# The gated graph layer: its degree term made by POOL and added by DVE, its new state turned by transposing DMAs

## The chip, the cores and the metric

The program runs on one core of a Trainium2 chip. The metric is the device time of one execution in microseconds, from the first to the last work of the core; lower is better. PE is the matrix engine, DVE the vector engine, ACT the scalar engine, POOL the GpSimd engine, and SP the engine whose queue issues the DMAs here.

## What is computed

The program runs four graph layers one after the other on 2048 nodes with 256 features: an attention layer, a layer of neighbour means, a gated layer of five steps, and a layer of hard attention. All use the same 0/1 adjacency matrix. Each layer normalises x, works, and adds its output to x. The change is in the third one.

```python
# the layer that the change touches, _L2_gnn_ref, with N = 2048 nodes, 256 features, 5 steps
Af = A.astype(prop_state.dtype)
AfT = Af.T
state = prop_state
for _ in range(N_STEPS):
    s_in = state @ in_W.T + in_b
    s_out = state @ out_W.T + out_b
    a_in = Af @ s_in
    a_out = AfT @ s_out
    a = jnp.concatenate([a_in, a_out, state], axis=-1)
    r = jax.nn.sigmoid(a @ r_W.T + r_b)
    z = jax.nn.sigmoid(a @ z_W.T + z_b)
    joined = jnp.concatenate([a_in, a_out, r * state], axis=-1)
    h_hat = jnp.tanh(joined @ h_W.T + h_b)
    state = (1.0 - z) * state + z * h_hat
out = jnp.tanh(state @ o1_W.T + o1_b) @ o2_W.T + o2_b

# around it, on x (2048 x 256) and one adjacency matrix adj (2048 x 2048)
h = jnp.maximum(_layernorm(x, axis=-1), 0.0)
x = x + _L1_gnn_ref(h, adj, ...)
h = jnp.maximum(_layernorm(x, axis=-1), 0.0)
x = x + _L2_gnn_ref(h, adj, ...)
```

## The kernel before

One block of code per layer, each with its own function per engine; the mean layer and the gated layer share a block. The order of the work on each engine is the order in which the code is written, and semaphores join the engines.

**The gated layer's data.** The state lies in SBUF in two forms, each as a high and a low f16 part: `sp_` with nodes on the partitions (16 tiles of 128 nodes, 4 blocks of 128 columns: 2 of high, 2 of low), and `st` with features on the partitions. Nodes are worked in four chunks of `CH` = 512 columns. The two adjacency forms `a_rows` and `a_cols` are fp8. The input and output weights are multiplied into the gate weights beforehand (`GatedWeights`, in the load phase), so a step is: neighbour sums X = A state and A^T state, and six gate tiles of 128 rows (0, 1 are r, 2, 3 are z, 4, 5 are h) from X, the state, and for h from r * state.

**The degree term.** The biases in_b and out_b go through the neighbour sum as well, and there give bias times degree. Before, this is a row product: `uv` holds the two bias rows, times the gate weights, at partitions 0, 1 (high part) and 32, 33 (low part); `deg_rows` holds the in and out degrees of the nodes on the same partitions (`DegreeRows`, L951 to L978, with a pattern of 34 columns). One matmul with 34 rows, L1382, opens each gate's PSUM bank.

**A step on PE** (L1429 to L1448). For each chunk j: the sums of chunk j+1 (`next_sums`, 128 matmuls L988, banks 0 to 3, one bank after the other), then the gates of chunk j (`gates`, banks 4 to 6 in turn). Gates 0 to 3 take 18 matmuls L1394 each. Gates 4 and 5 take 12 first, then, once r * state is there, 6 more each. So after the gates of chunk 2 those of chunk 3 follow at once. A gate waits until the tanh three gates earlier has read its bank (`gate_read`). `turn` transposes half a chunk of `st` by 8 PE transposes, L1421, into bank 7, and ACT's `keep` copies it to `sp_`, L1629; the turns stand in the gates of chunks 2 and 3 (`TURNS`), and those of chunk 3 in the middle of the sums of chunk 0 of the next step. `sp_` may be overwritten from the gates of chunk 2 on, since all sums of the step are done by then. At the end of a step the sums of chunk 1 follow, and these wait until ACT (L1595) and DVE (L1508) have read all four banks.

**DVE and ACT.** ACT writes the high part of the sums (L1595), DVE the low part (L1508). Per chunk, ACT does the six tanh (L1604), the high part of r * state (L1613) and of the new state (L1624). DVE does `s32` (the state in f32, L1516), p (L1522), the low part of r * state (L1526), then d, e and new (L1533, L1536, L1539) for two feature tiles, and the low part of the new state (L1543, `st_low`). After the fifth step follow the two output products (`hidden`, L1459; `output`, L1474), with parts of `hidden` placed among the last gates. POOL does nothing in this layer.

**Weights ahead of it.** In the load phase, between the transposes of the adjacency matrix, PE multiplies the weights (L1246, and L1256 for the two bias rows), DVE copies them out (L1280, L1286), and `Split` makes f16 parts of the 7 x 768 values per partition: a maximum on DVE (L463), its spread over the partitions by POOL (L481), the high part on ACT (L485), the low part on DVE (L477). The parts go to DRAM and come back ahead of the gated layer (L1034), then SP issues the biases (L1359 to L1362), for which DVE waits at L1502.

## Time and profile before

| | us |
|---|---|
| Median of 3 runs | 2038.36 (2035.95 to 2038.92) |
| Profiled execution | 2038.75 |
| Its span, first to last instruction | 2036.8 |
| PE busy | 1775.7 (87%) |
| DVE busy | 1016.5 (50%) |
| ACT busy | 844.2 (41%) |
| POOL busy | 89.0 (4%) |

The span is cut in 40 slices of 50.9 us; a digit is the busy share in tenths. Timelines give the start of a group of instructions, its length, engine, line and operation; a bracket tells the idle time of the engine just before and what ended it ("issue" is time for which nothing is named). PEld is the weight load of PE, which runs beside matmuls. A matmul's own time includes its latency, so the spacing of matmuls is read from starts. Some matmul records can be missing.

### The profile page before, as it was taken

The numbers are of one execution on the slowest core, as the hardware profiler recorded it, in microseconds if no ns is written. First come the engines' busy times: TensorE is split into PE (matmuls) and PEld (weight loads), VectorE is DVE, ScalarE is ACT, GpSimd is POOL, SyncE is SP. The second block draws the span as 40 slices with busy tenths as digits, with TensorE's granted clock in tenths as the row PEclk, the third lists the DMA queues.
The fourth block names the chain that finished last, engine by engine and source line by source line (L and its number), as shares of the span: only waits on it lengthen the run. The fifth ranks groups of instructions, "written<-read, shape, count | busy, mean of one in ns | idle before, by whom it ended". The sixth has DMA issues, their size and how long they took to land. (4 is left out here: it accounts for less than half of the span.)

```text
span 2036.8 us, 32936 instructions
## 1 busy us (share of the span) xinstructions
PE 1775.7 (87%) x13440; PEld 947.7 (47%) x13440; DVE 1016.5 (50%) x1783; ACT 844.2 (41%) x818; POOL 89.0 (4%) x33
## 2 busy tenths in 40 slices
PE   5378999699999999999999999999999857666666
PEld 4248999355444444444444444444444423333333
DVE  5779987946122212112122302221222578999998
ACT  5639985411111221112111311131111346888887
POOL 2000000000000000000000000000000000323231
PEclk9579999899999999999999999999999968999999
DMA  8421110001000000000000000000000016655555
GB/s 314 162 86 44 44 45 3 24 1 72 1 1 0 1 1 1 1 1 1 1 1 1 1 1 1 1 1 1 1 0 1 1 44 131 114 113 108 112 112 108
DMA packets 152428, 84.25 MB, mean 41 GB/s; under 512 B 138856, under 2 KB 146664, under 8 KB 148968
## 3 DMA queue, kind: packets, MB, share of 16 engines
q1 hardware_dynamic: 152304, 82.42, 15.8%
q8 instruction: 100, 1.64, 0.3%
q14 instruction: 24, 0.20, 0.0%
HBM read 36.91 MB, written 5.64 MB: 21 GB/s over the span
## 5 line engine op out<-in xcount | busy, mean ns | idle before, releaser
L988 PE MATMUL psum<-arena 128*128 128x512 fp8e4 x2816 | 615.2, 380 | 8.1 <-DVE arena L1508 7.5
L1394 PE MATMUL psum<-arena 128*128 128x512 f16 x2160 | 487.0, 380 | 0.0
L988 PEld LDWEIGHTS psum<-arena 128*128 128x128 f16 x2816 | 275.1, 98 | 339.5 <-issue 12.1
L1394 PEld LDWEIGHTS psum<-arena 128*128 128x128 f16 x2160 | 201.6, 98 | 253.7 <-issue 27.2
L1948 DVE CUSTOM_DVE_ANT_0 arena<-psum,arena 128x1024 f32<-128x1024 f32 x256 | 302.0, 1249 | 2.5 <-issue 1.2
L1508 DVE SCALAR_TENSOR_TENSOR arena<-psum,arena 128x512 f16<-128x512 f32 x80 | 55.3, 692 | 436.2 <-ACT arena L1595 436.2
L2034 ACT ACTIVATE arena<-arena 128x2048 fp8e4<-128x2048 f32 x128 | 249.1, 1993 | 45.5 <-DVE arena L1948 45.5
L1848 PE MATMUL psum<-arena 128*128 128x512 f16 x512 | 162.1, 402 | 99.9 <-DVE arena L1948 93.6
L1604 ACT ACTIVATE arena<-psum,arena,scales 128x512 f32<-128x512 f32 x120 | 93.3, 777 | 368.6 <-PE psum L1394 368.6
L689 PE MATMUL psum<-arena 128*128 128x132 f16 x2048 | 191.3, 222 | 12.9 <-DVE arena L802 7.3
L1595 ACT ACTIVATE arena<-psum 128x512 f16<-128x512 f32 x80 | 47.8, 597 | 365.0 <-PE psum L988 365.0
L689 PEld LDWEIGHTS psum<-arena 128*128 128x128 fp8e4 x2048 | 187.0, 99 | 16.3 <-issue 16.3
L694 PE MATMUL psum<-arena 128*128 128x66 f16 x2048 | 190.6, 196 | 0.7 <-issue 0.7
L694 PEld LDWEIGHTS psum<-arena 128*128 128x128 fp8e4 x2048 | 185.8, 97 | 0.9 <-issue 0.9
L928 ACT ACTIVATE arena<-arena 128x2048 fp8e4<-128x2048 f32 x88 | 167.7, 1988 | 5.8 <-PE psum L689 5.8
L1533 DVE SCALAR_TENSOR_TENSOR arena<-arena 128x512 f32<-128x512 f32 x40 | 27.5, 688 | 273.1 <-ACT arena L1604 273.1
L1848 PEld LDWEIGHTS psum<-arena 128*128 (+1 forms) x512 | 30.3, 99 | 182.2 <-DVE arena L1948 95.3
L1862 PEld LDWEIGHTS psum<-arena 128*128 128x128 fp8e4 x2048 | 80.5, 100 | 37.4 <-issue 11.0
L1862 PE MATMUL psum<-arena 128*128 128x64 f16 x2048 | 84.1, 196 | 5.7 <-DMA arena<-arena 5.7
L1988 POOL TENSOR_SCALAR arena<-arena 128x2048 f32<-128x2048 f32 x14 | 76.1, 5435 | 281.6 <-ACT arena L2025 281.6
L1522 DVE SCALAR_TENSOR_TENSOR arena<-arena 128x512 f32<-128x512 f32 x40 | 27.7, 691 | 109.7 <-ACT arena L1604 109.7
L802 DVE TENSOR_TENSOR arena<-arena 128x1024 uint32<-128x1024 uint32 x64 | 75.9, 1218 | 4.2 <-ACT arena L928 4.0
(202 smaller groups left out, 1352.9 us busy)
## 6 DMA issues: line engine op xcount, KB each, us to landing
arena<-in_adj_dram SPq DMA_DIRECT2D x16, 1024.0 KB, 5.7
arena<-s_rows_dram SPq DMA_DIRECT2D x8, 1024.0 KB, 4.9
arena<-arena SPq DMA_DIRECT2D x48, 128.0 KB, 2.3
parts_dram<-arena SPq DMA_DIRECT2D x1, 3392.0 KB, 11.5
arena<-parts_dram SPq DMA_DIRECT2D x1, 3392.0 KB, 10.9
arena<-in_L_WgT_dram SPq DMA_DIRECT2D x1, 2304.0 KB, 14.9
arena<-in_x_dram SPq DMA_DIRECT2D x1, 2048.0 KB, 10.4
arena<-arena SPq DMA_TRANSPOSE x128, 3.0
```

The costliest lines, as they stand in the source:

```text
L689: mm = nc.tensor.matmul(o, buffer[:, t * P:(t + 1) * P], fg[:, u, j, 0:2, :, :].rearrange("p a b v -> p (a b v)"), start=(j == 0 and t % 3 ...
L694: last = nc.tensor.matmul(o[:, 2 * V:4 * V], a_cols[:, j, t * P:(t + 1) * P], fg[:, u, j, 2, :, :].rearrange("p b v -> p (b v)"), start=Fa ...
L802: nc.vector.tensor_tensor(pairs32[p], pairs32[p], a_cols32[:, p, :], ALU.bitwise_and).then_inc(edge_made, 1)
L928: nc.scalar.activation(pairs[p][:, j % 2, :], s_rep[:, n % 2, :], ACT.Sigmoid, scale=STEEP, bias=small["steep_d"][:, j, n:n + 1], saturate ...
L988: mm = nc.tensor.matmul(c.psum[:, bank, :], values[:, j, k * P:(k + 1) * P], moving[b // FT][:, j, chunk * CH:(chunk + 1) * CH], start=(j ...
L1394: mm = nc.tensor.matmul(bank, mp[b][:, k, g * P:(g + 1) * P], mov, start=False, stop=(last and n == total))
L1604: nc.scalar.activation(out[:, g % FT, :], c.psum[:, GB + g % 3, :], ACT.Tanh, bias=bias[:, g:g + 1], scale=scale).then_inc(gate_read, 1)
L1848: mm = nc.tensor.matmul(c.psum[:, 2 * (m % 3) + q, :], qs[:, k % H, bass.ds((2 * i + k // H) * P, P)], ks[:, k % H, col:col + CH], start=T ...
L1862: mm = nc.tensor.matmul(c.psum[:, 6 + u, 2 * HD * h:2 * HD * (h + 1)], marks_t[:, k % 4, t // 2, :, t % 2], values[:, t, h, :, :].rearrang ...
L1948: nc.vector.tensor_tensor_reduce(scores[:, k % 4, at], c.psum[:, 2 * (m % 3):2 * (m % 3) + 2, :].rearrange("p b n -> p (b n)"), mask[:, (k ...
L1988: nc.gpsimd.tensor_scalar(mask[:, t % 2, :], mask[:, t % 2, :], bias, None, ALU.min).then_inc(mask_ready, 1)
L2034: nc.scalar.activation(marks[:, n % 4, :], scores[:, n % 4, :], ACT.Exp, bias=best[:, n % 4, 1:2], scale=-1.0, saturate=False).then_inc(ma ...
```

## The change

Three things. (1) L1382 is gone; the first of a gate's own matmuls opens the bank. `uv` becomes 12 columns in f32, one value per partition for each gate tile and direction. The two degree rows are written to DRAM and read back spread over all partitions (`deg_rows`, `deg_out`). POOL makes for each gate of each chunk a share of 128 x 512 by two tensor_scalar and one tensor_tensor, at most two ahead; DVE adds it onto the gate's PSUM bank (`degree_share`), and the tanh waits for that (`shared`) in place of PE. (2) `turn`, `keep` and `TURNS` are gone. SP issues four transposing DMAs per chunk, from `st` to `sp_`, when the sums of the step are done and the chunk's low part is there, and PE waits per chunk with its sums of chunk 0. (3) The weight parts have six rows in place of seven, and the two bias products are 24 matmuls with one column.

```diff
-PARTS_BYTES = 27136
+PARTS_BYTES = 22528
...
-            nc.vector.memset(c.pattern[:, 1:34:32], 1.0).then_inc(pattern_made, 1)
+            nc.vector.memset(c.pattern[:, 1:2], 1.0).then_inc(pattern_made, 1)
...
+        sp.dma_start(deg_dram, deg_rows[0:2, :]).then_inc(deg_stored, 16)
+
         sp.wait_ge(summed, FT * NC)
         sp.dma_start(S.weights.all, S.parts_dram).then_inc(reloaded, 16)
+        sp.wait_ge(deg_stored, 16)
+        for m, rows in enumerate((deg_rows, deg_out)):
+            sp.dma_start(rows, deg_dram[m, :].partition_broadcast(P)).then_inc(deg_spread, 16)
+        sp.wait_ge(deg_spread, 32)
...
-        self.NM = NM = (self.KT + 1) * self.G3
+        self.NM = NM = self.KT * self.G3
...
-        pe.wait_ge(self.io_made, 8)
-        for g in range(3):
-            for k in range(2 * FT):
-                mm = nc.tensor.matmul(c.psum[0:34, 4 + g, 0:D], self.io_b[:, k, :], self.wg[:, k, g * D:(g + 1) * D],
-                                      start=(k == 0), stop=(k == 2 * FT - 1))
+        for m in range(2):
+            for g in range(self.G3 // P):
+                at = self.G3 // P * m + g
+                for o in range(FT):
+                    mm = nc.tensor.matmul(c.psum[:, 4, at:at + 1], self.wg[:, FT * m + o, g * P:(g + 1) * P],
+                                          self.io_col[:, FT * m + o:FT * m + o + 1], start=(o == 0), stop=(o == FT - 1))
...
-        nc.vector.memset(self.io_b, 0.0).then_inc(self.io_zero, 1)
-        nc.vector.memset(self.uv, 0.0).then_inc(self.uv_zero, 1)
-        nc.vector.memset(self.m32t[:, self.KT, :], 0.0).then_inc(self.uv_zero, 1)
-        dve.wait_ge(self.io_zero, 1)
...
-                for at in (0, 32):
-                    nc.vector.tensor_copy(self.io_b[:, FT * m + k, at + m:at + m + 1],
-                                          self.io_col[:, FT * m + k:FT * m + k + 1]).then_inc(self.io_made, 1)
...
-        nc.vector.tensor_copy(self.m32t[0:34, self.KT, :].rearrange("p (g n) -> p g n", n=D), c.psum[0:34, 4:7, 0:D]
-                              ).then_inc(self.uv_kept, 1)
+        nc.vector.tensor_copy(self.uv[:, :], c.psum[:, 4, 0:2 * self.G3 // P]).then_inc(self.uv_kept, 1)
...
-        nc.vector.tensor_copy(self.uv[0:32, :], self.mp[0][0:32, self.KT, :]).then_inc(self.uv_set, 1)
-        nc.vector.tensor_copy(self.uv[32:64, :], self.mp[1][32:64, self.KT, :]).then_inc(self.uv_set, 1)
+        nc.vector.tensor_scalar(self.uv[:, :], self.uv[:, :], self.split.scale, None, ALU.mult).then_inc(self.uv_scaled, 1)
...
-    tr, tz, th, p32 = (c.view(F + (24 + 4 * k) * KB, [FT, CH], F32) for k in range(4))
+    tr, tz, th = (c.view(F + (24 + 4 * k) * KB, [FT, CH], F32) for k in range(3))
+    p32 = th
...
-    TURNS = ({}, {}, {1: (0, 0), 2: (0, 1), 3: (1, 0)}, {0: (1, 1), 2: (2, 0), 3: (2, 1)})
...
+        for s in range(STEPS - 1):
+            for j in range(NC):
+                sp.wait_ge(summed, CB * NC * (s + 1))
+                sp.wait_ge(st_high, FT * (NC * s + j + 1))
+                sp.wait_ge(st_low, FT * (NC * s + j + 1) + 1)
+                for k in range(2 * FT):
+                    sp.dma_start(sp_[:, 4 * j:4 * j + 4, k * P:(k + 1) * P], st[:, k, j * CH:(j + 1) * CH],
+                                 transpose=True).then_inc(sp_kept[j], 16)
...
-                total = 3 * len(kinds) + (1 if 0 in kinds else 0)
-                if 0 in kinds:
-                    nc.tensor.matmul(bank, uv[0:34, g * P:(g + 1) * P], deg_rows[0:34, j * CH:(j + 1) * CH],
-                                     start=first, stop=False)
-                    n = 1
+                total = 3 * len(kinds)
+                first = 0 in kinds
                 for k in kinds:
...
-                        mm = nc.tensor.matmul(bank, mp[b][:, k, g * P:(g + 1) * P], mov, start=False,
+                        mm = nc.tensor.matmul(bank, mp[b][:, k, g * P:(g + 1) * P], mov, start=(first and n == 1),
...
-        def turn(s, j, half):
-
-            passes(st_low, FT * (NC * s + j + 1) + 1)
-            passes(st_high, FT * (NC * s + j + 1))
-
-            passes(sp_kept, 2 * (NC * s + j) + half + 1)
-            for q in range(2):
-                t = j * (CH // P) + 2 * half + q
-                for k in range(4):
-                    mm = nc.tensor.transpose(c.bank16(TB)[:, (4 * q + k) * P:(4 * q + k + 1) * P],
-                                             st[:, k, t * P:(t + 1) * P], c.ident[:, :])
-            mm.then_inc(turned, 1)
...
-                passes(sp_kept, 2 * (NC * s + 3) + 1)
-                sums_of(0, list(range(0, 10)))
-                turn(s, 3, 0)
-                sums_of(0, [10, 11])
-                turn(s, 3, 1)
-                sums_of(0, [12, 13])
-                passes(sp_kept, 2 * NC * (s + 1) + 1)
-                sums_of(0, [14, 15])
+                for j in range(NC):
+                    passes(sp_kept[j], 16 * 2 * FT * (s + 1))
+                    sums_of(0, list(range(4 * j, 4 * j + 4)))
...
+        def degree_share(s, j, g):
+            n = GT * (NC * s + j) + g
+            dve.wait_ge(share_made, n + 1)
+            dve.wait_ge(gate_done, n + 1)
+            bank = c.psum[:, GB + g % 3, :]
+            nc.vector.tensor_tensor(bank, bank, shares[:, g % 2, :], ALU.add).then_inc(shared, 1)
...
+            for g in range(FT):
+                degree_share(s, j, g)
...
+            for g in range(FT, 2 * FT):
+                degree_share(s, j, g)
             if between:
                 between()
+            for g in range(2 * FT, 3 * FT):
+                degree_share(s, j, g)
             for k in range(FT):
...
+    def gpsimd(pool):
+        pool.wait_ge(after.deg_spread, 32)
+        for n in range(STEPS * NC * GT):
+            j, g = n // GT % NC, n % GT
+            chunk, share = slice(j * CH, (j + 1) * CH), shares[:, n % 2, :]
+            if n >= 2:
+                pool.wait_ge(shared, n - 1)
+            nc.gpsimd.tensor_scalar(share, deg_in[:, chunk], uv[:, g:g + 1], None, ALU.mult).then_inc(parts_made, 1)
+            if n:
+                pool.wait_ge(share_made, n)
+            nc.gpsimd.tensor_scalar(out_share, deg_out[:, chunk], uv[:, GT + g:GT + g + 1], None, ALU.mult
+                                    ).then_inc(parts_made, 1)
+            pool.wait_ge(parts_made, 2 * n + 2)
+            nc.gpsimd.tensor_tensor(share, share, out_share, ALU.add).then_inc(share_made, 1)
+
...
-                act.wait_ge(gate_done, GT * (NC * s + j) + g + 1)
+                act.wait_ge(shared, GT * (NC * s + j) + g + 1)
...
-        def keep(s, j, half):
-            act.wait_ge(turned, 2 * (NC * s + j) + half + 1)
-            t = j * (CH // P) + 2 * half
-            nc.scalar.activation(sp_[:, t:t + 2, :].rearrange("p t n -> p (t n)"), c.bank16(TB),
-                                 ACT.Copy).then_inc(sp_kept, 1)
-
...
-                keep(s, 3, 0)
-                keep(s, 3, 1)
```

The places in the order that this moves (in the first: a name beginning with gw_ behind "waits" stands for `sp_kept`, whose number it shares). On PE, in the loop over the steps, gates 0 to 2 of chunk 2, before:

```order
L1382 MATMUL psum<-arena 128x512 [waits r_gate_read]
L1394 MATMUL psum<-arena 128x512 x18
L1367 REGISTER_ALU
L1382 MATMUL psum<-arena 128x512 [waits r_gate_read]
L1394 MATMUL psum<-arena 128x512 x18
L1367 REGISTER_ALU
L1367 ISA [waits r_st_low,r_st_high]
L1421 MATMUL psum<-ident,arena 128x128 [waits gw_uv_zero]
L1421 MATMUL psum<-ident,arena 128x128 x7
```

A gate opens with the 34-row matmul, and from gate 1 on a turn may follow it; after the change each gate is the 18 matmuls alone. On PE, the end of a step, with the sums of the next step's chunk 0, after:

```order
L1399 MATMUL psum<-arena 128x512 [waits r_rs_low,r_rs_high]
L1399 MATMUL psum<-arena 128x512 x11
L1375 ISA
L1375 REGISTER_ALU [waits r_x_low]
L989 MATMUL psum<-arena 128x512 [waits gw_h_made]
L989 MATMUL psum<-arena 128x512 x31
L989 MATMUL psum<-arena 128x512 [waits gw_m_kept]
L989 MATMUL psum<-arena 128x512 x31
L989 MATMUL psum<-arena 128x512 [waits gw_m_made]
L989 MATMUL psum<-arena 128x512 x31
L989 MATMUL psum<-arena 128x512 [waits gw_loaded]
L989 MATMUL psum<-arena 128x512 x31
```

The sums now come in four groups of 32 matmuls, each behind the DMAs of one chunk. On DVE, the update of a chunk, from `s32` to d of the first tile, after:

```order
L1510 TENSOR_TENSOR arena<-arena 128x512
L1501 ISA
L1504 TENSOR_TENSOR psum<-psum,arena 128x512 [waits r_gate_done,r_share_made]
L1501 REGISTER_ALU
L1504 TENSOR_TENSOR psum<-psum,arena 128x512 [waits r_gate_done,r_share_made]
...
L1522 SCALAR_TENSOR_TENSOR arena<-arena 128x512 [waits r_rs_high] x2
L1501 REGISTER_ALU
L1504 TENSOR_TENSOR psum<-psum,arena 128x512 [waits r_gate_done,r_share_made] x3
L1501 REGISTER_ALU
L1504 TENSOR_TENSOR psum<-psum,arena 128x512 [waits r_gate_done,r_share_made]
L1532 REGISTER_ALU
L1533 SCALAR_TENSOR_TENSOR arena<-arena 128x512 [waits r_gate_read]
```

The six additions stand in DVE's order two ahead of p, and four ahead of d.

## Rows read from the trace of the kernel before

**Rows 1.** The page: engines over the span, and PE's busy tenths in 40 slices.
```profile
PE 1775.7 (87%) x13440; PEld 947.7 (47%) x13440; DVE 1016.5 (50%) x1783; ACT 844.2 (41%) x818; POOL 89.0 (4%) x33
PE   5378999699999999999999999999999857666666
```

**Rows 2.** A stretch of one step: from:to, length, busy per engine, granted clock, DMA.
```profile
756.00:975.00 219.00, 217.68 (x1032) 96.59 (x1032) 47.82 (x73) 46.30 (x66) 0.00 (x0) 1.00 0.00 1
```

**Rows 3.** Timeline, gates of chunk 0: start, length, engine, line, operation, idle before.
```profile
569.02 0.09 PEld L1382 LDWEIGHTS psum<-arena 34*128 34x128 f16 x1 [0.42 <-issue]
569.34 4.06 PE L1394 MATMUL psum<-arena 128*128 128x512 f16 x18
573.33 0.09 PEld L1382 LDWEIGHTS psum<-arena 34*128 34x128 f16 x1 [0.42 <-issue]
...
590.26 27.51 PEld L988 LDWEIGHTS psum<-arena 128*128 128x128 f16 x128
```

**Rows 4.** Timeline, PE's weight loads around a turn in a gate and in the sums.
```profile
675.99 0.09 PEld L1382 LDWEIGHTS psum<-arena 34*128 34x128 f16 x1 [0.42 <-issue]
...
680.75 0.09 PEld L1382 LDWEIGHTS psum<-arena 34*128 34x128 f16 x1
...
743.04 0.65 PEld L1421 LDWEIGHTS psum<-ident,arena 128*128 128x128 f16 x8
743.65 3.18 PEld L988 LDWEIGHTS psum<-arena 128*128 128x128 f16 x16
```

**Rows 5.** Timeline, the ends of chunks 2 and 3 of step 1.
```profile
698.51 0.69 DVE L1533 SCALAR_TENSOR_TENSOR arena<-arena 128x512 f32<-128x512 f32 x1 [14.56 <-ACT arena L1604]
698.88 0.09 PEld L1382 LDWEIGHTS psum<-arena 34*128 34x128 f16 x1 [0.42 <-issue]
...
702.62 1.47 DVE L1543 TENSOR_TENSOR arena<-arena 128x512 f16<-128x512 f32 x2
...
725.78 17.15 PEld L988 LDWEIGHTS psum<-arena 128*128 128x128 f16 x80
...
729.82 1.47 DVE L1543 TENSOR_TENSOR arena<-arena 128x512 f16<-128x512 f32 x2
...
756.15 27.32 PEld L988 LDWEIGHTS psum<-arena 128*128 128x128 f16 x128 [1.97 <-issue]
```

**Rows 6.** Line L1508 in the gated layer: count, busy us, mean ns.
```profile
L1508 DVE SCALAR_TENSOR_TENSOR arena<-psum,arena 128x512 f16<-128x512 f32 x73 | 50.5, 692 | 411.0 <-ACT arena L1595 411.0
```

**Rows 7.** POOL's operations (mean ns), and DVE's L1948 (min/median/max ns) of the last layer.
```profile
L1988 POOL TENSOR_SCALAR arena<-arena 128x2048 f32<-128x2048 f32 x14 | 76.1, 5435 | 281.6 <-ACT arena L2025 281.6
L191 POOL CAST arena<-arena 128x2048 fp8e4<-128x2048 int32 x5 | 9.5, 1905 | 26.5 <-DMA arena<-in_adj_dram 26.5
...
L1948 DVE CUSTOM_DVE_ANT_0 arena<-psum,arena x256: 1216/1250/1282, 1709.5 to 2025.3; 128x1024 f32<-128x1024 f32 x128
```

**Rows 8.** Line L1793, the transposing DMAs of the last layer (ns on the queue).
```profile
L1793 SPq DMA_TRANSPOSE arena<-arena x128: 1231/1232/1485, 1715.2 to 2029.3; - x128
...
DMA to landing us min/median/max: 3.0/3.0/4.9
```

**Rows 9.** Timeline, PE's first wait behind the layer's last gates.
```profile
1611.09 3.40 PE L1474 MATMUL psum<-arena 128*128 128x256 f16 x24 [1.80 <-DVE arena L1570]
```

**Rows 10.** Timeline of the load phase, the weight products; and line L629.
```profile
35.61 5.37 PE L1256 MATMUL psum<-arena 128*34 128x256 f32 x24
...
42.00 5.75 DVE L463 TENSOR_REDUCE scales<-arena 128x1 f32<-128x5376 f32 x1
...
100.01 1.86 PE L629 MATMUL psum<-arena 128*128 128x16 f32 x8 [14.22 <-DMA arena<-in_L_a_dram]
```

**Rows 11.** Timeline, and a DMA issue (KB, us to landing), ahead of the layer.
```profile
504.42 0.33 SPq L1359 DMA_DIRECT2D arena<-in_L_gbcol_dram  x1
...
529.02 0.17 DVE L1503 TENSOR_SCALAR arena<-arena 128x6 f32<-128x6 f32 x1
...
arena<-parts_dram SPq DMA_DIRECT2D x1, 3392.0 KB, 10.9
```

More of the change, by code:

```diff
@@ L1433, in step @@
                 if more or j < NC - 1:
-                    gates(s, j, {g: (lambda h=h: turn(s, *h)) for g, h in TURNS[j].items()} if more else None)
+                    gates(s, j)
                 else:
@@ L1636, in step @@
                 if more or j < NC - 1:
[L1637 removed]
+                    update(s, j)
                 else:
```

63 lines of the change are left out of this document (33 added, 30 removed).

## The prediction

> **What bounds the kernel now.** I read the page first: PE is busy 87% of the span, and from slice 11 to slice 32 of 40 its digit stands at 9 [rows 1]. That stretch is the gated layer. The stretches of one step each then show how tight it is: in the 219 us from 756 to 975, PE is busy 217.68 us, DVE 47.82, ACT 46.30, POOL 0, DMA 0, at a granted clock of 1.00 [rows 2]. A step is 219.2 us: those and the idle time. So in this layer PE's instruction stream is the time, and whatever leaves PE is worth its own duration as long as DVE, ACT, POOL and the DMAs still answer in time.  The only idle of PE in a step is 1.97 us, at its end, where the next sums wait for the last DVE residue [rows 5].
>
> **The degree matmul leaves PE.** Inside a gate the trace shows more than one matmul's worth. L1382 starts at 569.02 and again at 573.33: a gate is 4.31 us. The 18 matmuls L1394 between them span 4.06 us, of which the last one's own 0.38 is latency, so 17 intervals make 3.68 us and one makes 0.216 [rows 3]. 18 x 0.216 = 3.89, so L1382 costs 0.42, twice a matmul: PE's weight loader is idle for 0.42 us ahead of its load. The same kind of wait ahead of L988 at 590.26, where the PSUM bank changes too, leaves no idle time, so the gap belongs to the 34-row matmul and not to the semaphore waits at a gate's head, which stay [rows 3]. There are 6 in each of 20 chunks: 120 x 0.42 = **50.4 us**. The least that can go is the matmul's own interval of 0.216 (a rival, below).
>
> **The transposes leave PE and ACT.** A gate with a turn behind it lasts from 675.99 to 680.75, 4.76 us against 4.31: 0.45 for a turn of 8 transposes, since it also covers part of L1382's gap. The two turns inside the next step's sums cost 0.61 each (743.04 to 743.65) [rows 4]. Per step 6 x 0.45 + 2 x 0.61 = 3.92; four steps have them: **15.7 us**. ACT loses 32 copies, off the path: no gain.
>
> **What DVE gets.** 120 additions of a share onto a PSUM bank. The nearest row is L1508, which reads one PSUM and one SBUF operand of 512 values: 0.69 us [rows 6]. That is 4.2 us more per chunk on an engine that is busy 48 of 219 us [rows 2]. On the path it counts only where a bank must be read again: gate g waits for the tanh of gate g-3, two gate periods (7.8 us) after that gate ended; 0.69 + 0.78 fits. The tightest place is chunk 3, whose gates follow those of chunk 2 at once. Let T be the end of chunk 2's gates (698.88). Before, DVE ends the state update at T+5.2 [rows 5]. Now the addition of gate 5, from T+0.1 to T+0.8, stands ahead of it, where DVE had begun at T-0.4 [rows 5], behind the tanh of gate 4: a shift of 1.2, T+6.4. Then s32 (2 x 0.69), the first addition and its tanh: T+9.3. Gate 3 of chunk 3 needs it at T + 3 x 3.89 = T+11.7. Margin 2.4 us, cost 0. After the last chunk nothing covers the addition (PE then waits for DVE [rows 9]; the shift of 1.2 less what the hidden groups hide): **+0.9 us**.
>
> **What POOL gets.** Three operations of 512 values per gate, on an idle engine. Bounds per operation: L191 makes 2048 values in 1.905 us, so 0.48; L1988, a tensor_scalar in f32, takes 5.43 for 2048, so 1.36 [rows 7]. I take 1.36, the same operation: 3 x 1.36 and some 0.2 of semaphores make 4.3 us per share, 26 us per chunk. Chunks 0 and 1 last 27.6 (sums) + 23.3 (108 matmuls), so POOL waits there. Chunks 2 and 3 have 12 gates in 46.6 us against 10 shares of 4.3 (two are ready ahead): the last share comes up to 4 us late, at the end of chunk 3, where it lands in the cover of the next paragraph. Cost 0.
>
> **What the DMA queue gets.** Four transposes of 128 x 512 per chunk behind st_low. Those of chunks 0 to 2 are issued while gates of chunks 2 and 3 run. Chunk 3's are the ones that matter. Before, st_low of chunk 3 ends at 731.29, T'+5.5 for T' = 725.78 [rows 5]; now T'+6.7, or T'+10.7 with the late share. The transposes of the last layer, twice as large, take 1.23 us on the queue and 3.0 to land [rows 8]: 3 x 1.23 + 3.0 = 6.7, so T'+13.4 to T'+17.4. PE meanwhile sums tiles 0 to 11, 96 matmuls of 0.216 = 20.7 us. Margin 3.3 us or more: cost 0; if that cover were gone, each late us would cost 4 us over the four step ends. The 1.97 us at the step's end stays, since ACT and DVE still follow the last bank.
>
> **Start and middle.** In the load phase the weight products sit in one chain: L1256 on PE (5.4 us), a copy L1286, the maximum L463 (5.75 us), POOL, the two passes of the split over the same 5376 values, two copies [rows 10]. One row of seven is gone from the split: 5.75/7 = 0.82 for the maximum, an estimated 0.75 for each pass; the copies shrink from 768 columns to 12, an estimated 1.3 together: 3.6 in all. On PE, 24 products with one column and 128-column f32 loads take the place. L629 is such a pair at half the granted clock: 8 in 1.86 us, 0.23 each [rows 10]. 48 of them are 11.2 us at that clock, 5.6 at the full clock that this stretch has. So +0.2 to +5.8; I take 0.2, by the stretch's clock: **-3.4 us** (bounds -3.6 and +2.2). Before the gated layer SP waits for two more spreads ahead of the biases. The biases are issued at 504.42 and DVE needs them at 529.02. The two spreads are 1024 KB together, under a third of the reload that lands in 10.9, and the reload itself is a sixth smaller [rows 11]: over 20 us of cover, cost 0.
>
> **The sum.** -50.4 - 15.7 - 3.4 + 0.9 = -68.6 us. The profiled execution took 2038.75 us, 0.4 over the median: 2038.75 - 68.6 = **1970 us**.
>
> **Rivals.**
> POOL and DVE hold each other up. The trace has no POOL operation beside a DVE operation with two SBUF inputs; L1948, with one, varies by only 1216 to 1282 ns over 256 instances of which POOL runs beside a quarter [rows 7]. From T on, DVE has ten such operations ahead of the first addition (d, e, new and st_low twice, s32 twice), while POOL has six of its own. If they alternate, five of 1.36 us push in: 9.3 + 6.8 = T+16.1, and PE stands 4.4 us at gate 3 of chunk 3. Four steps make 17.6; the last step has three hidden groups of 1.3 us (six matmuls) ahead of that gate, so 0.5. At the step's end 6.7 + 6.8 + 6.7 = 20.2 is just inside 20.7, and with a late share 3.5 us outside: 0 to 14 over four. About 1990 us, between 1970 (operations of 0.48) and 2002. The Trainium skill states it as a rule ("SBUF — State Buffer", section "SBUF: two separate sides": a DVE operation with two SBUF inputs and a GpSimd operation lock the shared ports against each other for the whole instruction). It speaks against this change.
> Transposes slower. If four go one after another at 3.0 each and the share is late: 10.7 + 12 = 22.7, 2 us per step end, 1978 us.
> The change does not give the gap back. If 0.2 of the 0.42 belongs to a gate's start, PE saves 0.216 x 120 = 25.9: 1994 us. Against it: from L1394 to L988 the bank changes without a gap [rows 3].
> Slower than before: POOL becomes the bound of the layer. A chunk of PE work is 51 us now and 54.8 before, so the kernel is slower once a share takes more than 54.8/6 = 9.1 us, 3.0 per operation. At 9.2 us: 20 x (55.2 - 51) = 84 more, 2054 us. It needs 2.2 times the dearest row.
>
> **How the numbers follow.** The forecast has 0.50, POOL against DVE 0.33, slow transposes 0.06, the gap that stays 0.05, POOL as bound 0.03, anything else 0.03. Range: from 1963 (turns in the gates worth 0.61 as in the sums, 3.8 us more, and 3 us for the spread of the runs) to 1998, which takes in most of the second case. Own range of the forecast 1963 to 1977. A measurement here tells apart about 0.2%, 4 us. Faster 0.94 (all but the last two), within 0.2% 0.02, slower 0.04.
>
> **What would show it.** Right: a gate of 3.89 us between first matmuls of gates, no idle at their weight loads; steps 205.1 us apart; L1504 near 0.69 us; transposes landed before PE reaches tile 12. Wrong: PE idle ahead of gate 3 or 4 of chunk 3 with DVE named (POOL against DVE; then L1533 to L1543 also read longer than 0.69 beside POOL), idle at tile 12 with the DMA named, POOL operations above 1.36 us, or a load phase that ends later.

## The result and the profile after

| | before | after |
|---|---|---|
| median | 2038.59 us (4 runs) | 1981.56 us (4 runs, 1981.38 to 1983.90) |
| the profiled execution, its span | 2038.75, 2036.8 | 1981.70, 1979.9 |
| ratio, 95% interval | 1 | 0.9726, 0.9709 to 0.9742 |

The change saves 57.0 us. The forecast was 68.6 less, 1970 us with a range of 1963 to 1998: the direction and most of the sum hold, and 11.6 us of the saving is missing. The measured time lies above the 1963 to 1977 that the prediction gave as the forecast's own range. It stands between the forecast and the first rival (about 1990), a little nearer to the rival.

The page of the changed kernel, the engines over the span, and POOL's and PE's busy tenths [rows 1]:

```profile
PE 1714.0 (87%) x13088; PEld 932.3 (47%) x13088; DVE 1149.8 (58%) x1891; ACT 813.7 (41%) x786; POOL 654.9 (33%) x393
...
PE   5378989789999999999999999999999566666666
...
POOL 2000000000155563558155905582557200222221
```

PE has 352 instructions fewer (120 degree matmuls and 256 transposes gone, 24 more in the load phase), 61.7 us of busy time; POOL has 360 more (3 x 120) and 566 us. In some slices of the gated layer POOL's digit is 8 or 9, though it is busy a third of the span. That is the first warning: its work is not spread over a step as PE's is.

One step's stretch (from:to, length, busy of PE, its weight loads, DVE, ACT and POOL, granted clock, DMA) [rows 2]:

```profile
750.00:956.00 206.00, 203.45 (x942) 91.63 (x941) 75.06 (x96) 38.57 (x56) 113.10 (x72) 1.00 0.05 11
```

DVE went from 48 to 75 us per step and POOL from 0 to 113. The timeline of PE's weight loads in the gates of chunk 0 [rows 3]:

```profile
560.00 2.69 PEld L989 LDWEIGHTS psum<-arena 128*128 128x128 f16 x13
562.80 23.19 PEld L1399 LDWEIGHTS psum<-arena 128*128 128x128 f16 x108
586.11 3.98 PEld L989 LDWEIGHTS psum<-arena 128*128 128x128 f16 x19
```

All 108 matmuls of six gates run as one group, with no idle time at a gate's head: 23.3 us, 3.89 per gate. That much is as forecast. The waits of PE from 535 to 1372, four steps with the wait at either end (what waited, for what: us in total, times, longest):

```profile
PE psum L989 <- DVE arena L1495: 7.5, 5, 1.5
PE psum L1399 <- ACT arena L1618: 3.5, 4, 0.9
PE psum L989 <- DMA arena<-arena: 0.7, 4, 0.2
```

The first row is the old wait at a step's end (1.50 on PE, 1.97 by the loader's rows). The other two are new, once per step each: a gate that waits for a tanh, and sums that wait for the transposes. They stand in chunk 3. PE's weight loads there, from gate 0 of chunk 2 on:

```profile
687.98 11.54 PEld L1399 LDWEIGHTS psum<-arena 128*128 128x128 f16 x54
700.85 6.17 PEld L1399 LDWEIGHTS psum<-arena 128*128 128x128 f16 x30 [1.33 <-issue]
707.21 4.99 PEld L1399 LDWEIGHTS psum<-arena 128*128 128x128 f16 x24 [0.19 <-issue]
712.32 20.60 PEld L989 LDWEIGHTS psum<-arena 128*128 128x128 f16 x96
733.57 6.60 PEld L989 LDWEIGHTS psum<-arena 128*128 128x128 f16 x32 [0.65 <-issue]
742.14 2.93 PEld L989 LDWEIGHTS psum<-arena 128*128 128x128 f16 x15 [1.97 <-issue]
```

The first row holds gates 0 to 2 of chunk 3 (54 matmuls): the end of chunk 2's gates is T = 688.2. Gate 3 follows after 1.33 us of idle loader, and tile 12 (the 32 of 733.57) after 0.65. With the usual spacing of loads taken off, PE loses 1.03 and 0.35 us, 1.4 in a step. The same steps begin, by their first load behind the 1.97, at 535.36, 742.14, 948.92, 1155.69 and 1362.48: 206.78 us each, 219.19 before.

What DVE does between T and its first addition of chunk 3 [rows 5]:

```profile
688.73 0.70 DVE L1504 TENSOR_TENSOR psum<-psum,arena 128x512 f32<-128x512 f32 x1 [0.86 <-POOL arena L1600]
689.34 0.68 DVE L1533 SCALAR_TENSOR_TENSOR arena<-arena 128x512 f32<-128x512 f32 x1
690.06 0.69 DVE L1536 SCALAR_TENSOR_TENSOR arena<-arena 128x512 f32<-128x512 f32 x1
690.79 1.06 DVE L1539 SCALAR_TENSOR_TENSOR arena<-arena 128x512 f32<-128x512 f32 x1
691.77 0.68 DVE L1533 SCALAR_TENSOR_TENSOR arena<-arena 128x512 f32<-128x512 f32 x1
692.49 1.64 DVE L1536 SCALAR_TENSOR_TENSOR arena<-arena 128x512 f32<-128x512 f32 x1
694.16 1.06 DVE L1539 SCALAR_TENSOR_TENSOR arena<-arena 128x512 f32<-128x512 f32 x1
695.15 1.78 DVE L1543 TENSOR_TENSOR arena<-arena 128x512 f16<-128x512 f32 x2
696.96 2.36 DVE L1510 TENSOR_TENSOR arena<-arena 128x512 f32<-128x512 f16 x2
699.24 1.28 DVE L1504 TENSOR_TENSOR psum<-psum,arena 128x512 f32<-128x512 f32 x2
```

And POOL beside it:

```profile
688.68 1.56 POOL L1594 TENSOR_SCALAR arena<-arena,uv 128x512 f32<-128x512 f16 x1
690.22 1.96 POOL L1597 TENSOR_SCALAR arena<-arena,uv 128x512 f32<-128x512 f16 x1
692.27 1.31 POOL L1600 TENSOR_TENSOR arena<-arena 128x512 f32<-128x512 f32 x1
693.56 2.00 POOL L1594 TENSOR_SCALAR arena<-arena,uv 128x512 f32<-128x512 f16 x1
...
700.02 1.56 POOL L1594 TENSOR_SCALAR arena<-arena,uv 128x512 f32<-128x512 f16 x1 [1.26 <-DVE psum L1504]
701.56 2.63 POOL L1597 TENSOR_SCALAR arena<-arena,uv 128x512 f32<-128x512 f16 x1
...
709.96 1.56 POOL L1594 TENSOR_SCALAR arena<-arena,uv 128x512 f32<-128x512 f16 x1
711.49 1.56 POOL L1597 TENSOR_SCALAR arena<-arena,uv 128x512 f32<-128x512 f16 x1
```

Undisturbed, a share is 1.56 + 1.56 + 1.27, and shares are 4.43 us apart, against 4.3 forecast. Beside DVE's update operations of both engines are longer: POOL's products take up to 2.0 instead of 1.56 (2.63 at 701.56), and DVE's L1539 takes 1.06, the second L1536 1.64, the pairs L1543 and L1510 1.78 and 2.36, where before they took 0.69, 0.69, 1.47 and 1.29. Not every operation is longer: L1533 takes 0.68 in all its 40 instances, and the one at 689.34 lies wholly inside POOL's operation of 688.68, which keeps its 1.56. The first addition starts at T+11.0, where the prediction's sum gives T+7.8. From there DVE waits for POOL; its additions in the rest of chunk 3:

```profile
710.01 0.70 DVE L1504 TENSOR_TENSOR psum<-psum,arena 128x512 f32<-128x512 f32 x1 [3.73 <-POOL arena L1600]
...
718.86 0.70 DVE L1504 TENSOR_TENSOR psum<-psum,arena 128x512 f32<-128x512 f32 x1 [3.73 <-POOL arena L1600]
```

The last is added at T'+6.3 (T' = 712.5, the end of chunk 3's gates). The update ends at 727.05, the transposes are on the queue from 727.13 (5.12 us for four; the last starts at 730.98 and lands at 733.47), and PE has been ready for tile 12 since 733.25.

Six shares lie between the addition of 688.73 and that of 718.86, 5.0 us each instead of 4.43. Of the 3.5 us more, 2.3 are POOL's longer operations beside DVE, and 1.26 is POOL standing at 700.02 until DVE's late first addition frees a share buffer. At 4.43 each the last addition would have come at T'+2.8.

After the last step the same late share has no cover at all. PE's wait there [rows 9]:

```profile
1553.62 4.21 PE L1461 MATMUL psum<-arena 128*128 128x256 f16 x24 [5.75 <-DVE arena L1570]
```

**The books of the two traces.** Four steps: 4 x (219.19 - 206.78) = 49.6 us less. The last step with its wait, from its first load to the matmul behind the wait: before 1413.70 to 1611.09, now 1362.48 to 1553.62, 6.25 less. The layer starts 1.6 earlier (536.96 and 535.36). Behind it 0.6 is given back. Together 56.9, and the spans differ by 56.9.

### The profile page after: what moved, and what is told of

Same layout as the page of the kernel before. It is cut to its first block and busy times, and to the rows that moved or that the text cites. A ratio compares the mean times of both kernels' runs of the same rounds, so it can differ in the third digit from the quotient of the medians.

```text
span 1979.9 us, 32817 instructions
## 1 busy us (share of the span) xinstructions
PE 1714.0 (87%) x13088; PEld 932.3 (47%) x13088; DVE 1149.8 (58%) x1891; ACT 813.7 (41%) x786; POOL 654.9 (33%) x393
## 3 DMA queue, kind: packets, MB, share of 16 engines
q8 instruction: 100, 1.64, 0.3%
## 5 line engine op out<-in xcount | busy, mean ns | idle before, releaser
L1399 PE MATMUL psum<-arena 128*128 128x512 f16 x2160 | 470.0, 379 | 3.5 <-ACT arena L1618 3.5
L989 PEld LDWEIGHTS psum<-arena 128*128 128x128 f16 x2816 | 274.5, 98 | 343.0 <-issue 13.8
L1594 POOL TENSOR_SCALAR arena<-arena,uv 128x512 f32<-128x512 f16 x120 | 212.2, 1769 | 538.7 <-DVE psum L1504 465.7
L1399 PEld LDWEIGHTS psum<-arena 128*128 128x128 f16 x2160 | 210.7, 98 | 259.6 <-issue 6.1
L1855 PE MATMUL psum<-arena 128*128 128x512 f16 x512 | 162.4, 403 | 99.5 <-DVE arena L1955 93.1
L1504 DVE TENSOR_TENSOR psum<-psum,arena 128x512 f32<-128x512 f32 x120 | 83.1, 696 | 272.1 <-PE psum L1399 201.3
L1597 POOL TENSOR_SCALAR arena<-arena,uv 128x512 f32<-128x512 f16 x120 | 204.9, 1707 | 0.0
L690 PEld LDWEIGHTS psum<-arena 128*128 128x128 fp8e4 x2048 | 186.5, 99 | 16.7 <-issue 16.7
L695 PEld LDWEIGHTS psum<-arena 128*128 128x128 fp8e4 x2048 | 185.5, 97 | 2.1 <-issue 2.1
L1600 POOL TENSOR_TENSOR arena<-arena 128x512 f32<-128x512 f32 x120 | 153.6, 1280 | 10.0
```

The lines of the kernel that those rows point to most:

```text
L690: mm = nc.tensor.matmul(o, buffer[:, t * P:(t + 1) * P], fg[:, u, j, 0:2, :, :].rearrange("p a b v -> p (a b v)"), start=(j == 0 and t % 3 ...
L695: last = nc.tensor.matmul(o[:, 2 * V:4 * V], a_cols[:, j, t * P:(t + 1) * P], fg[:, u, j, 2, :, :].rearrange("p b v -> p (b v)"), start=Fa ...
L989: mm = nc.tensor.matmul(c.psum[:, bank, :], values[:, j, k * P:(k + 1) * P], moving[b // FT][:, j, chunk * CH:(chunk + 1) * CH], start=(j ...
L1399: mm = nc.tensor.matmul(bank, mp[b][:, k, g * P:(g + 1) * P], mov, start=(first and n == 1), stop=(last and n == total))
L1594: nc.gpsimd.tensor_scalar(share, deg_in[:, chunk], uv[:, g:g + 1], None, ALU.mult).then_inc(parts_made, 1)
L1597: nc.gpsimd.tensor_scalar(out_share, deg_out[:, chunk], uv[:, GT + g:GT + g + 1], None, ALU.mult).then_inc(parts_made, 1)
```

## The experiments

Each is timed against the kernel before on its own chip, where that has a median of 2036.9 to 2037.5 us. "Step" is the distance of the steps' first loads; it does not depend on the load phase. The theory: PE's instructions were costed rightly, and what is missing comes from POOL, by two ways, longer DVE operations beside it and shares that come late. The rivals: the removed PE work is worth less than said; or the addition on DVE itself, or the transposes, cost it.

| run | median us | ratio (95%) | step us | wait after the last step, us |
|---|---|---|---|---|
| before | 2036.9 to 2037.5 | 1 | 219.19 | 1.80 |
| after, once more (e10) | 1981.65 | 0.9731 (0.9717 to 0.9744) | 206.84 | 5.80 |
| e1 degree part alone | 2002.80 | 0.9834 (0.9818 to 0.9851) | 212.01 | 5.77 |
| e2 transposes alone | 2021.77 | 0.9924 (0.9907 to 0.9940) | 215.61 | 1.81 |
| e5 no degree term | 1972.10 | 0.9679 (0.9663 to 0.9695) | 205.41 | 1.80 |
| e3 POOL idle | 1973.97 | 0.9689 (0.9673 to 0.9705) | 205.41 | 2.84 |
| e4 DVE makes the products | 1972.64 | 0.9682 (0.9666 to 0.9698) | 205.41 | 3.86 |
| e11 the same, once more | 1973.11 | 0.9689 (0.9676 to 0.9703) | 205.41 | 3.86 |
| e7 three share buffers | 1975.55 | 0.9702 (0.9685 to 0.9718) | 206.34 | 2.84 |
| e9 POOL's third operation with one input | 1985.55 | 0.9748 (0.9728 to 0.9767) | 207.43 | 7.23 |
| e8 four POOL operations | 2064.59 | 1.0132 (1.0115 to 1.0149) | 223.14 to 224.38 | 13.95 |
| e6 a 128-row matmul for the 34-row one | 2010.76 | 0.9868 (0.9853 to 0.9883) | 214.16 | 1.80 |

**The two halves apart.** e1 is the changed kernel with the turns back on PE and ACT:

```
+                    gates(s, j, {g: (lambda h=h: turn(s, *h)) for g, h in TURNS[j].items()} if more else None)
-                for j in range(NC):
-                    passes(sp_kept[j], 16 * 2 * FT * (s + 1))
-                    sums_of(0, list(range(4 * j, 4 * j + 4)))
+                sums_of(0, list(range(0, 10)))
+                turn(s, 3, 0)
```

> The changed kernel with the 8 PE transposes and ACT's copies back, so only the degree part of the change. Theory (PE's time adds up; a turn behind a gate without the 34-row matmul costs its full 0.61): against the changed kernel 32 x 0.61 = 19.5 us more, less the stalls at gate 3 of chunk 3 (4 x 1.0) and at the step's end (4 x 0.35), since PE's gates are longer: 1981.6 + 19.5 - 5 = 1996 us. Rival (a turn costs 0.45 in a gate, as in the prediction's sum): 24 x 0.45 + 8 x 0.61 = 15.7, 1992 us.

It came out at 2002.8, 7 us above that, though the 32 turns cost less than the 19.5 us expected (14.3 by e2's steps). What brings it above is in its own waits (four steps):

```profile
PE psum L1419 <- ACT arena L1655: 10.8, 8, 1.6
```

L1419 is the turn, L1655 ACT's copy of the turned tiles out of PSUM. That copy stands in ACT's order behind a tanh, the tanh now waits for an addition, the addition for a share. PE waits 1.1 and 1.6 us for it in chunk 3 of every step, 2.7 x 4 = 10.8 us. So the halves are not independent: the degree part alone pushes a wait into the turns, which the transposing DMAs take away again.

e2 is the kernel before with the turns made by DMAs:

```
-        def turn(s, j, half):
...
-                passes(sp_kept, 2 * (NC * s + 3) + 1)
-                sums_of(0, list(range(0, 10)))
-                turn(s, 3, 0)
+                for j in range(NC):
+                    passes(sp_kept[j], 16 * 2 * FT * (s + 1))
+                    sums_of(0, list(range(4 * j, 4 * j + 4)))
```

> The kernel before with only the transposes moved to DMAs; the 34-row matmul stays and POOL does nothing. Theory (0.45 per turn in a gate, 0.61 in the sums, DMAs hidden): 2038.6 - 15.7 = 2023 us, steps 215.3 us apart, no idle ahead of tile 12, because without the POOL and DVE work of the degree part st_low is there 5.5 us after the gates and lands at 12. Rival (DMAs late by themselves): idle ahead of tile 12 and more than 2023.

15.3 us less than its kernel before, and 3.58 per step, where the prediction had 3.92. No wait for a DMA appears in its gated layer. The two halves alone save 34.3 + 15.3 = 49.6 against the kernel before of their own chip. Together they save 55.9 by the same measure (e10), 57.0 in the first comparison.

**Is PE's part sized rightly?** e5 drops the degree term: no share on POOL, no addition on DVE, and the tanh reads the bank behind the gate.

```
-            for g in range(FT):
-                degree_share(s, j, g)
...
-        for n in range(STEPS * NC * GT):
...
-            nc.gpsimd.tensor_tensor(share, share, out_share, ALU.add).then_inc(share_made, 1)
+        pool.sem_inc(share_made, 1)
...
-                act.wait_ge(shared, GT * (NC * s + j) + g + 1)
+                act.wait_ge(gate_done, GT * (NC * s + j) + g + 1)
```

> The changed kernel without the degree term altogether: POOL makes no share, DVE adds none, the tanh waits for PE. It leaves that part of the result out. Theory (what the prediction missed sits in the shares' supply and in POOL working beside DVE): the 1.0 us ahead of gate 3 of chunk 3, the 0.35 at the step's end (5.4 in four steps) and 4.5 us behind the last gates go: 1981.6 - 9.9 = 1972 us, steps 205.4 apart. Rival (the miss is in PE's own stream or in the load phase): 1978 or more, steps still above 206.

1972.1 us and a step of 205.41: 13.78 us less per step than before, where the prediction had 14.0, 0.9 us over the four steps. The rival that PE's work was worth less falls.

**Is it the addition?** e3 lets DVE add as the changed kernel does, but from shares that POOL filled once with zeros; it leaves the degree term out.

```
-            dve.wait_ge(share_made, n + 1)
+            dve.wait_ge(share_made, 1)
...
+        nc.gpsimd.memset(shares, 0.0).then_inc(share_made, 1)
```

> The changed kernel with shares that POOL fills once, with zeros, ahead of the loop; DVE still adds one per gate. It leaves out making the degree term. Theory (POOL's rate and its work beside DVE are the cost): no stall at gate 3 of chunk 3 and at the step's end, 0.9 us behind the last gates in place of 4.5: 1981.6 - 5.4 - 3.6 = 1973 us, and L1533 to L1543 at 0.69 us each. Rival (the added 0.7 us on DVE is the cost): within 3 us of 1981.6.

1974.0 us, a step of 205.41 as without any addition. Its DVE timeline of the same place:

```profile
690.84 0.68 DVE L1533 SCALAR_TENSOR_TENSOR arena<-arena 128x512 f32<-128x512 f32 x1
...
692.28 0.69 DVE L1539 SCALAR_TENSOR_TENSOR arena<-arena 128x512 f32<-128x512 f32 x1
...
693.61 0.69 DVE L1536 SCALAR_TENSOR_TENSOR arena<-arena 128x512 f32<-128x512 f32 x1
694.34 0.69 DVE L1539 SCALAR_TENSOR_TENSOR arena<-arena 128x512 f32<-128x512 f32 x1
...
697.66 1.29 DVE L1504 TENSOR_TENSOR psum<-psum,arena 128x512 f32<-128x512 f32 x2
```

From the first of these to the first addition it is 6.82 us here and 9.90 in the changed kernel. The 3.08 between them are the longer operations: 0.37 for each L1539, 0.95 for the second L1536, 0.31 and 1.07 for the two pairs, 3.07. Here chunk 2's gates end at 690.05, so the addition starts at T+7.6, within 0.2 of the prediction's T+7.8. So the additions cost a step nothing, and the two waits in chunk 3 belong to POOL. What the addition does cost is the last wait: 2.84 against 1.80.

**Which of POOL's two ways?** e7 gives POOL a third share buffer, so that it can be one gate further ahead; the operations stay.

```
+    shares = [c.view(F + at * KB, [CH], F32) for at in (36, 38, 60)]
...
-            if n >= 2:
-                pool.wait_ge(shared, n - 1)
+            if n >= 3:
+                pool.wait_ge(shared, n - 2)
```

> The changed kernel with three share buffers in place of two, so POOL may be three shares ahead. Supply theory (shares come late in chunks 2 and 3, since a share takes 4.43 us against a gate of 3.88): the last shares of chunk 3 come one share earlier, up to 3.7 us less behind the last gates and 0.35 less at the step's end: 1981.6 - 1.4 - 3 = 1977 us; the stall at gate 3 of chunk 3 stays, since it comes from DVE operations stretched beside POOL. Rival (only contention counts): within 1 us of 1981.6.

1975.55 us. Its PE waits in the four steps:

```profile
PE psum L989 <- DVE arena L1496: 7.5, 5, 1.5
PE psum L1400 <- ACT arena L1619: 3.1, 4, 0.8
```

The wait for the transposes is gone and the last wait falls from 5.75 to 2.84, the value of e3. The wait at gate 3 stays, 0.8 four times (0.93 by the steps, 206.34 against 205.41). So the losses divide by place: gate 3 is lost to DVE's longer operations, and the step's end and the last wait to late shares. The causes don't divide as cleanly, since in the changed kernel part of the shares' lateness comes from the two engines holding each other up (the 3.5 us above); the third buffer covers that part too, and no run separates it from POOL's own price.

e9 asks which POOL operation lengthens DVE's. The third takes one tensor instead of two; the out-degree is left out thereby.

```
-            nc.gpsimd.tensor_tensor(share, share, out_share, ALU.add).then_inc(share_made, 1)
+            nc.gpsimd.tensor_scalar(share, share, uv[:, g:g + 1], None, ALU.add).then_inc(share_made, 1)
```

> The changed kernel with POOL's third operation, the sum of two tensors, replaced by one with a single tensor input. It leaves the out-degree term out. Question: which POOL operation stretches DVE's. If two-input POOL operations block DVE's two-input operations for their whole length, L1536's 1.64 us (it waits for L1600) falls to 1.06 or less and the chain behind the gates is 1 us shorter; the stall at gate 3 of chunk 3 goes from 1.0 to about 0. If any POOL operation blocks alike, L1536 stays at about 1.6.

DVE, same place:

```profile
692.56 0.68 DVE L1533 SCALAR_TENSOR_TENSOR arena<-arena 128x512 f32<-128x512 f32 x1
693.28 1.06 DVE L1536 SCALAR_TENSOR_TENSOR arena<-arena 128x512 f32<-128x512 f32 x1
694.37 0.69 DVE L1539 SCALAR_TENSOR_TENSOR arena<-arena 128x512 f32<-128x512 f32 x1
```

The 1.64 is gone; no L1536 is above 1.07. So L1536 pays 0.95 behind POOL's two-input operation and 0.37 beside a one-input one. The chain from L1533 to the first addition is 7.79 us (690.13 to 697.92) instead of 9.90. PE's weight loads in chunk 3:

```profile
699.54 6.17 PEld L1399 LDWEIGHTS psum<-arena 128*128 128x128 f16 x30 [0.45 <-issue]
707.47 4.87 PEld L1399 LDWEIGHTS psum<-arena 128*128 128x128 f16 x24 [1.76 <-issue]
```

The idle ahead of gate 3 falls from 1.33 to 0.45, as the expectation had it, and PE has no wait there. A new wait of 1.3 us stands ahead of gate 5, which waits for a tanh as gate 3 did. The kernel is no faster for the change: as a one-input operation the third takes 1.57 instead of 1.27, a share 4.75 us, and shares come later (last wait 7.23).

**Where is POOL the bound?** e8 makes the out-degree's product twice, a fourth operation on POOL.

```
+            nc.gpsimd.tensor_scalar(out_share, deg_out[:, chunk], uv[:, GT + g:GT + g + 1], None, ALU.mult
+                                    ).then_inc(parts_made, 1)
+            pool.wait_ge(parts_made, 3 * n + 3)
```

> The changed kernel with a fourth POOL operation per share, a repeat of the second product: 6.0 us per share in place of 4.43. Supply theory: the 12 gates of chunks 2 and 3 (46.6 us) need 10 shares of 6.0; the last additions come some 16 us later than now, the transposes of chunk 3 start that much later, and PE, which has 20.7 us of sums as cover and had 0.35 too little, stands 10 to 16 us at each of four step ends and as long behind the last gates: 2030 to 2060 us. Rival (supply has slack, contention is what costs): a third more contention, 1983 to 1988 us.

2064.6 us, slower than before and 4.6 above the expected range, with shares 6.09 us apart (additions at 717.17, 723.26, 729.35). PE in chunk 3:

```profile
708.14 8.99 PE L1399 MATMUL psum<-arena 128*128 128x512 f16 x30 [5.29 <-ACT arena L1621]
718.83 5.34 PE L1399 MATMUL psum<-arena 128*128 128x512 f16 x24 [1.70 <-ACT arena L1621]
...
749.82 9.06 PE L989 MATMUL psum<-arena 128*128 128x512 fp8e4 x32 [4.93 <-DMA arena<-arena]
```

1.66 us more per share cost 83 us. Between the two runs, break-even with the kernel before lies near 4.43 + 1.66 x (2037 - 1981.6) / 83 = 5.5 us per share, an estimate by a straight line; the prediction had set it at 9.1.

**A version without POOL.** e4 has the changed kernel's DMAs, but DVE adds both products straight onto the bank, and POOL does nothing in the layer.

```
-            nc.vector.tensor_tensor(bank, bank, shares[:, g % 2, :], ALU.add).then_inc(shared, 1)
+            nc.vector.scalar_tensor_tensor(bank, deg_in[:, chunk], uv[:, g:g + 1], bank, ALU.mult, ALU.add
+                                           ).then_inc(parts_made, 1)
+            dve.wait_ge(parts_made, n + 1)
+            nc.vector.scalar_tensor_tensor(bank, deg_out[:, chunk], uv[:, GT + g:GT + g + 1], bank, ALU.mult, ALU.add
+                                           ).then_inc(shared, 1)
```

> The changed kernel with both degree products on DVE: two scalar_tensor_tensor from the f16 degree row onto the PSUM bank per gate, POOL idle. Theory (POOL's rate and its work beside DVE are the cost, DVE's own 0.7 us is not): DVE has 1.5 us per gate ahead of d, st_low of chunk 2 at T+7.3, the first tanh of chunk 3 read at T+10.9 against T+11.7: no stall; behind the last gates 1.7 us: 1981.6 - 5.4 - 2.8 = 1973 us. Rival (what counts is the length of the chain through DVE, whoever makes the share): the extra 0.75 us per gate makes the stall at gate 3 of chunk 3 longer than 1.0 and the time 1983 or more.

Since it differs from the changed kernel by half a per cent, both ran again on one chip:

> The changed kernel once more, beside the version whose products are made by DVE, on one chip and with more rounds, since the two differ by about half a per cent. Expected from its earlier time: 1981.5 us, 0.973 of before.

> The version in which DVE adds both products of the degree term to the bank (two scalar_tensor_tensor per gate, POOL idle), once more beside the changed kernel. If POOL's shares cost what the earlier runs say (1.37 us per step end and gate 3, and the tail), it stands about 9 us below the changed kernel, 1972 to 1973 us, 0.968 of before; if the earlier difference was one of chips, the two agree within 4 us.

1973.1 and 1981.65 us, and 1972.6 the first time. Its two operations in the whole trace (count, busy us, mean ns, idle before):

```profile
L1508 DVE SCALAR_TENSOR_TENSOR psum<-arena,uv,psum 128x512 f32<-128x512 f16 x120 | 90.7, 756 | 4.3
L1505 DVE SCALAR_TENSOR_TENSOR psum<-arena,uv,psum 128x512 f32<-128x512 f16 x120 | 90.3, 753 | 180.5 <-PE psum L1399 180.5
```

Two operations of 0.75 on DVE replace one of 0.70 there and 4.4 us of POOL. The step is 205.41, without a new wait; only the last wait is 3.86. It beats both kernels, by 8.5 us the changed one.

**What the 0.42 belongs to.** e6 is the kernel before with one line of the gate changed:

```
-                    nc.tensor.matmul(bank, uv[0:34, g * P:(g + 1) * P], deg_rows[0:34, j * CH:(j + 1) * CH],
+                    nc.tensor.matmul(bank, mp[0][:, 0, g * P:(g + 1) * P], st[:, 0, j * CH:(j + 1) * CH],
```

> The kernel before, with the 34-row matmul L1382 of each gate replaced by one over all 128 partitions (a weight tile and a state tile that are at hand); so the degree term is left out and a wrong product stands in its place, and the number of matmuls, the waits at a gate's head, the turns and everything else stay. Tells apart what the 0.42 us ahead of L1382's load belongs to. If to the 34-row operand between 128-row ones: no idle ahead of that load, a gate of 19 x 0.216 = 4.10 us instead of 4.31, 120 x 0.21 = 25 us less in 120 gates, a step of 219.2 - 30 x 0.21 = 213 to 214 us, about 2013 us. If to the gate's head (the bank that changes, the waits, the register instruction): the idle and the gate of 4.31 stay, about 2037 us, and then the gap's disappearance in the changed kernel needs another reason.

PE's weight loads in the gates of chunk 0 [rows 3], and around a turn in chunk 2:

```profile
564.33 0.10 PEld L1382 LDWEIGHTS psum<-arena 128*128 128x128 f16 x1
564.54 3.77 PEld L1394 LDWEIGHTS psum<-arena 128*128 128x128 f16 x18
568.43 0.10 PEld L1382 LDWEIGHTS psum<-arena 128*128 128x128 f16 x1
...
676.99 0.65 PEld L1421 LDWEIGHTS psum<-ident,arena 128*128 128x128 f16 x8
...
681.54 0.54 PEld L1421 LDWEIGHTS psum<-ident,arena 128*128 128x128 f16 x6
```

As many matmuls, the same waits, the same bank changes, and a gate is 4.10 us instead of 4.31, with no idle time: the gap belongs to the 34-row operand. The kernel is 26.7 us faster, the step 214.16, 5.03 less. (The expectation counts 30 gates to a step; there are 24, and 24 x 0.21 = 5.04.) The last two rows carry a second reading: a gate with a turn lasts 4.55 here, so a turn is 0.45 though there is no gap that it could cover.

## Why the prediction came out as it did

**The number and the signs.** 1981.6 us lies in the stated range because that range was stretched to 1998 for the first rival; the forecast's own mechanism, with POOL and DVE costing nothing inside a step, gives 1963 to 1977. The signs named for that rival appeared: idle ahead of gate 3 of chunk 3, update operations above 0.69 us. So did idle at tile 12 with the DMA named, POOL's products at 1.56 instead of 1.36, and steps of 206.78 instead of 205.1. PE's terms were right; the two terms "cost 0" were not.

**The degree matmul, 120 x 0.42 = 50.4: right.** Steps without any degree term are 13.78 shorter, of which the turns are 3.58 (e2), which leaves 10.2 for 24 gates, 0.425 each. Its reason is shown too: the gap is the 34-row operand's, and the rival by which half of it stays is out (e6).

**The turns, 15.7: 1.4 too high.** The 0.61 for the turns in the sums was read from the weight loader's rows. On PE's rows of e1 a turn there lasts from 735.60 to 736.05, 0.45, as in the gates. 8 x 0.45 = 3.6 per step, and e2 has 3.58. The remark that a turn in a gate "also covers part of L1382's gap" explained a difference that does not exist.

**The addition on DVE, cost 0 inside a step: right for the addition alone** (e3), and the +0.9 at the end is 1.04 (1.80 to 2.84). **"Margin 2.4 us, cost 0" failed**, since the row behind T+9.3 came from an engine beside an idle POOL. The first addition starts at T+11.0 for T+7.8, 3.2 late: 0.3 for the share of gate 5 (d starts at T+1.1, not T+0.8) and 3.1 from the longer operations, less 0.2 that the sum had too much (e3's T+7.6). From its start to gate 3's first matmul it is another 1.64 (699.24 to 700.88), where the sum had 1.47. 3.2 + 0.2 - 2.4 = 1.0, and PE loses 1.03 at gate 3, 4.1 us over four steps. This is the rival "POOL and DVE hold each other up": it is at work, at the place it named, but pushes in 3.1 us and not 6.8, and gate 3 costs 1.0 and not 4.4.

**POOL's price, 4.3 per share: 4.43 where POOL works alone, right in the sum but not in its parts.** The two products take 1.56 each and not 1.36, and the third operation and the semaphores less than they were given. Beside DVE's update a share took 5.0, which the prediction's paragraph on POOL has nowhere. **"The last share up to 4 us late, where it lands in the cover. Cost 0": failed twice.** In the four steps the last share is added at T'+6.3 (3.5 of it from the two engines holding each other up), the update then takes 2.0 more than before beside POOL (719.47 to 727.05 against 5.58 in rows 5), and the state's low part is ready at T'+14.5 and not T'+10.7. With 6.5 for the transposes that is 21.0 against the cover of 20.7: 0.35 per step, 1.4. And the last step has no such cover: its sums are not hidden behind 96 matmuls, and each us by which the share is late stands in the last wait. 5.75 - 2.84 = 2.9 us (e3 and e7 have the 2.84). The prediction priced the end of the last step with the addition's 0.9 alone, and forgot there the 4 us that it had worked out itself a paragraph later.

**The transposes on the queue: right.** 1.27 on the queue, 2.5 to land, 6.5 from the update's end to PE's first matmul of tile 12, against 6.7.

**Load phase, -3.4: -1.6 in this trace.** The maximum went from 5.75 to 4.95, as forecast, and PE's 48 columns took 5.93. From the first bias product to DVE's first operation behind the split (L231, now L232) the chain takes 24.0 us (36.12 to 60.12) instead of 27.1 (35.61 to 62.69), 3.1 less, so the forecast's sum nearly holds for it. But it is not all that sets the layer's start: over the ten traces of the new load phase (after and all but e2 and e6) the layer starts between 534.5 and 539.0, where the three of the old one have 536.3 to 537.0. The means are 535.9 and 536.7, only 0.8 apart, so what this part of the change is worth isn't settled. The late ones (e3 537.2, e4 539.0) are late from the load phase on (their maximum L464 starts at 45.4 us, 42.3 here); why isn't settled either.

**The sum.** 68.6 - 56.9 = 11.7. Gate 3 makes 4.1, step ends 1.4, late share in the last wait 2.9, turns and degree gap together 0.8, the addition 0.1, load phase 1.8, behind the layer 0.6: 11.7.

**POOL as bound: the threshold was wrong.** 9.1 us per share is the mean over a step. POOL cannot work ahead by more than two shares, so what counts is the stretch in which gates follow gates, chunks 2 and 3: there PE asks for 12 shares in 46.6 us. With e8's 6.09 us the kernel is already slower than before. The case needed some 1.1 us more per share, not the 4.8 of the prediction, and 0.03 was too small a chance for that.

## What to carry to other kernels

Before a helper engine gets work, look at the stretch where its results are asked for fastest, not at the mean over a period: with two buffers ahead, idle time elsewhere is of no use, and a third buffer was worth 6 us here. Do not take a DVE duration from rows beside an idle POOL if the change fills POOL. Where there is a choice, leave the work on one of the two, since 1.5 us of DVE per gate were better than 0.7 of DVE and 4.4 of POOL. And follow each lateness through the last iteration too, where the cover that hid it is missing.

## What the runs showed of the hardware

- **A 34-row matmul between 128-row ones costs 0.42 us, one of 128 rows 0.216.** The gap of 0.42 us stands before its load and is gone when the rows are 128 (e6). A kernel that keeps such a product on PE would gain by operands with all 128 rows; that version with the right result was not run.
- **POOL beside DVE, both on SBUF.** DVE's scalar_tensor_tensor with two SBUF inputs of 512 f32 takes 0.68 to 0.69 us beside an idle POOL (e3). Beside a one-input POOL operation some take 1.06 (38 of 40 L1539) and others no longer than alone (L1533, 0.68 in all 40); behind a two-input one L1536 takes 1.64. POOL's one-input operations grow from 1.56 to 1.96 and up to 2.6. DVE's addition, with one operand in PSUM, never exceeds 0.70 in 120 instances. The Trainium skill ("SBUF — State Buffer", section "SBUF: two separate sides") says that a DVE instruction with two SBUF inputs contends with a GpSimd instruction that reads SBUF, and one with at most one, outside the 2-port perf modes, does not. The traces agree in that, in the gated layer, only DVE operations with two SBUF inputs are ever longer, though not each of them is. The Trainium skill, in the same section, also says that whoever comes first holds the ports for the whole instruction and the other fully blocks. Behind the two-input operation that fits: L1536 starts at 692.49 and loses 0.95 us, which is to 693.44, near the end of POOL's L1600 at 693.58. For one-input operations the measurement is against it, as far as a POOL record's ends can be trusted (the profile's spans on POOL are rough): L1533 of 689.34 runs in 0.68 inside a POOL operation of 688.68 to 690.24 that takes no longer either, and L1539 starts at 690.79 inside one of 690.22 to 692.18 and has ended at 691.85, 0.37 longer than alone. How the two share there, the runs don't tell.
- **POOL's prices** on 128 x 512, where nothing holds it up: tensor_scalar 1.56 us from f16 to f32 and 1.57 from f32 (e9), tensor_tensor in f32 1.27. The operation with two tensors is the cheaper one.
